# Relative positions: a sum on VectorE, or an accumulating read begun by POOL

## The chip, the cores and the metric

The kernel runs on one core of one Trainium2 chip. The metric is the device time of one execution in microseconds. The engines are PE (TensorE), DVE (VectorE), ACT (ScalarE), POOL (GpSimd) and SP (SyncE, which here only issues DMAs).

## The reference

The program is a small vision tower on 16 images: a noisy patch embedding, attention with relative positions, a mixture of 8 experts with two chosen per token, a plain self attention and a second mixture. The change lies in the attention. Per image there are 64 tokens and 8 heads of 64:

```python
a = einsum('bnqh,bnkh->bnqk', q, k) * scale
pos_scores = einsum('bnqh,nvh->bnqv', q, emb) * scale
a = a + relative_causal_reshape(pos_scores)   # row q reads its v shifted by q
a = softmax(a + mask, axis=-1)                # mask: -1000 above the diagonal
```

## The kernel before, in words

The 1024 tokens are handled in NT = 8 tiles of 128 rows, each of two images. For a tile PE computes, for 8 heads, the key scores (64 columns a head) and the position scores (64 a head) into two PSUM banks (line 722). ACT copies the position half to `pos_sb` (line 434) and the key half to `score` (line 438).

The shift by the row number is done by DRAM. SP writes `pos_sb` to `rel_dram` in rows of 1024 numbers, where each head has 64 position scores and 64 constant mask values (`write_rel`, line 242), and reads it back with a row step of 1023, so that each row comes back one place further on (`read_rel`, line 208). The mask values are written once, from `pads` (line 231). There are NREL = 4 buffers in DRAM and in SBUF, so a tile's write waits until the read four tiles earlier has landed. The read is two transfers, one for each half of the partitions, each with its own place in DRAM. SP's queue has them in a fixed order: write 0, write 1, read 0, write 2, read 1, write 3, read 2, read 3, write 4, write 5, read 4, and so on.

VectorE then adds `rel_sb` to `score` (`add_rel`, line 1115), takes the row maximum (line 1120) and subtracts it (line 1124). ACT takes the exponential in place (line 444), VectorE the row sum (line 1129) and its reciprocal (line 1133), and POOL multiplies the tile by it (line 331). PE turns the tile (line 761), ACT copies it (line 478), PE multiplies by the values (line 794), ACT copies the heads (line 493), PE applies the output weights (line 773), and VectorE adds the residual (line 1174) and takes norm statistics.

Each engine's order is written out by hand, with semaphores between engines. In one turn of VectorE's loop (line 1161) stand: add of tile t+1, row sum of t, maximum of t+1, reciprocal of t, shift of t+1, residual and statistics of t-3. POOL's loop (line 326) has one multiplication per tile, and behind it some norm work. PE's projections of the second half of the tokens run until about 50 us beside the scores of tiles 2 to 6, and the first expert's products follow the attention.

Of the kernel before, what the change touches and what calls it, by code (L numbers as in the profile page):

```python
# [19 lines left out]
ALU = mybir.AluOpType  # L20
# [39 lines left out]
def tower(nc, x_cols, tok_w, tok_eps, qkv_w, pos_w, small, consts, moe0, moe0_b1, moe0_b2, moe1, rel_dram, comb_dram, out):  # L60
# [5 lines left out]
             "ln_stats", "ln_moments", "ln_eps", "ln_rstd", "ln_out",  # L66
             "turned", "xt_hi", "xt_lo", "qkv_w_hi", "qkv_w_lo",
             "qkv_full", "q_ready", "k_ready", "k_ready_dve", "v_ready", "v_ready_act", "emb_full", "emb_ready",
             "scores_full", "pos_ready", "qk_ready", "rel_added", "row_max", "shifted", "probs", "prob_sum",
             "prob_rsum", "normed", "probs_turned", "probs_t", "heads_full", "heads_t", "mixed_full", "h1_ready",  # L70
             "gate_w_hi", "gate_w_lo", "router_full", "router", "share", "shared", "combT_full", "combT", "comb_out",
             "w_hi", "w_lo", "p1_full", "silu", "h_hi", "h_hi_act", "h_lo", "y_full", "y_scaled", "acc", "acc_start",
# [7 lines left out]
    with ExitStack() as ctx:  # L80
# [59 lines left out]
        with ExitStack() as att:  # L140
            k_emb = sb(att, "k_emb", NP, B + 1, L)
            v_sb = sb(att, "v_sb", NT, HEADS * HD)
            score = sb(att, "score", NS, NP, 2, L)
            probs_t = sb(att, "probs_t", 2, NP, P)
            heads_t = sb(att, "heads_t", 3, NP, P)
            q_sb = sb(att, "q_sb", NP, B, L)
            qw_hi = sb(att, "qw_hi", 3 * HEADS * HD, dt=F32R)
            qw_lo = sb(att, "qw_lo", 3 * HEADS * HD, dt=F32R)
            qw = sb(att, "qw", 3 * HEADS * HD)
            pw = sb(att, "pw", HEADS * HD)  # L150
            pos_sb = sb(att, "pos_sb", NREL, 2 * NP, L)
            rel_sb = sb(att, "rel_sb", NREL, 2 * NP, L)
            pads = sb(att, "pads", 2 * NP, L)
            srow = sb(att, "srow", 3, NT, 8)

# [43 lines left out]
        block = ctx.enter_context(nc.Block())  # L199


        def read_rel(sp, t):
            n, k = t % NREL, t // NREL
            sp.wait_ge(S["rel_out", n], 16 * (k + 1))
            if k:
                sp.wait_ge(S["rel_added"], t - NREL + 1)
            for n2 in range(2):
                sp.dma_start(rel_sb[n2 * L:(n2 + 1) * L, n],
                             bass.AP(tensor=rel_dram.tensor, offset=n * P * 1024 + n2 * L * 1024 + L - 1,
                                     ap=[[1024 - 1, L], [2 * L, 2 * NP], [1, L]])).then_inc(S["rel_in", n], 16)  # L210

        @block.sync
        def _(sp):
            sp.dma_start(eps[:], tok_eps).then_inc(S["in_eps"], 16)
            sp.dma_start(tw[:, 0:2], tok_w[:, 0:2]).then_inc(S["in_tok_w0"], 16)
            sp.dma_start(x_in[:, 0], x_cols[:, 0]).then_inc(S["in_x0"], 16)
            sp.dma_start(tw[:, 2:4], tok_w[:, 2:4]).then_inc(S["in_tok_w1"], 16)
            sp.dma_start(x_in[:, 1], x_cols[:, 1]).then_inc(S["in_x1"], 16)
            sp.dma_start(cst[:], consts).then_inc(S["in_consts"], 16)
            sp.dma_start(pw[0:FREQS], pos_w).then_inc(S["in_pos"], 16)  # L220
            sp.dma_start(sml[:], small).then_inc(S["in_small"], 16)
            sp.dma_start(qw[:], qkv_w).then_inc(S["in_qkv"], 16)

            for e in range(2):
                sp.dma_start(raw[e][:], moe0[e]).then_inc(S["in_raw", e], 16)
                sp.dma_start(b1[e][:], moe0_b1[e]).then_inc(S["in_b1", e], 16)
                sp.dma_start(b2s[e][:], moe0_b2[e]).then_inc(S["in_b2", e], 16)

            sp.wait_ge(S["pads_made"], 1)
            for n in range(NREL):  # L230
                sp.dma_start(bass.AP(tensor=rel_dram.tensor, offset=n * P * 1024 + L, ap=[[1024, P], [2 * L, 2 * NP], [1, L]]),
                             pads[:]).then_inc(S["pads_out"], 16)
            sp.dma_start(m1[:], moe1).then_inc(S["in_moe1"], 16)
            sp.wait_ge(S["pads_out"], 16 * NREL)


            def write_rel(t):
                n, k = t % NREL, t // NREL
                sp.wait_ge(S["pos_ready"], t + 1)
                if k:  # L240
                    sp.wait_ge(S["rel_in", n], 32 * k)
                sp.dma_start(bass.AP(tensor=rel_dram.tensor, offset=n * P * 1024, ap=[[1024, P], [2 * L, 2 * NP], [1, L]]),
                             pos_sb[:, n]).then_inc(S["rel_out", n], 16)

            write_rel(0)
            for t in range(1, NREL):
                write_rel(t)
                read_rel(sp, t - 1)
            read_rel(sp, NREL - 1)
            write_rel(NREL)  # L250
            for t in range(NREL + 1, NT):
                write_rel(t)
                read_rel(sp, t - 1)
            read_rel(sp, NT - 1)


            for e in (2, 3):
                sp.wait_ge(S["w_lo"], e - 1)
                sp.dma_start(raw[e % 2][:], moe0[e]).then_inc(S["in_raw", e % 2], 16)
            sp.wait_ge(S["combT"], 1)  # L260
            sp.dma_start(comb_dram, comb_t[0:NT * E0]).then_inc(S["comb_out"], 16)
            sp.wait_ge(S["comb_out"], 16)
            for e in range(E0):
                if e >= 2:
                    sp.wait_ge(S["silu"], 8 * (e - 1))
                    sp.dma_start(b1[e % 2][:], moe0_b1[e]).then_inc(S["in_b1", e % 2], 16)
                    if 4 <= e + 1 < E0:
                        sp.wait_ge(S["w_lo"], e)
                        sp.dma_start(raw[(e + 1) % 2][:], moe0[e + 1]).then_inc(S["in_raw", (e + 1) % 2], 16)
                    sp.wait_ge(S["y_scaled"], 2 + 2 * (e - 1))  # L270
                    sp.dma_start(b2s[e % 2][:], moe0_b2[e]).then_inc(S["in_b2", e % 2], 16)
                sp.dma_start(comb_bc[e % 2][:], bass.AP(tensor=comb_dram.tensor, offset=e * TOK, ap=[[0, P], [1, TOK]]))\
                    .then_inc(S["in_comb", e % 2], 16)

            out_v = out.rearrange("(t b) l x -> (b l) t x", b=2)
            for c in range(2):
                sp.wait_ge(S["h4_ready"], c + 1)
                sp.dma_start(out_v[:, c * TH:(c + 1) * TH], h_a[:, c * TH:(c + 1) * TH]).then_inc(S["out_done"], 16)
            sp.wait_ge(S["out_done"], 32)
# [3 lines left out]
        def _(pool):  # L283
# [39 lines left out]
            for e in range(2):  # L323
                low_weights(e, e)

            for t in range(NT):
                a = score[:, t % NS].rearrange("p n b j -> p (n b) j")
                if t == 7:
                    rstd_of(1, 0)
                pool.wait_ge(S["prob_rsum"], t + 1)  # L330
                pool.tensor_tensor(a, a, srow[:, 2, t].unsqueeze(2).broadcast_to([P, 8, L]), ALU.mult)\  # L331
                    .then_inc(S["normed"], 1)
# [57 lines left out]
        def _(act):  # L390
# [37 lines left out]
            def copy_scores(t):  # L428

                both = banks[:, 2 * (t % 2):2 * (t % 2) + 2].rearrange("p b (n s j) -> p b n s j", n=NP, s=2)  # L430
                act.wait_ge(S["scores_full"], t + 1)
                if t >= NREL:
                    act.wait_ge(S["rel_out", t % NREL], 16 * (t // NREL))
                act.activation(pos_sb[:, t % NREL].rearrange("p (b n) c -> p b n c", b=2), both[:, :, :, 1], ACT.Copy)\
                    .then_inc(S["pos_ready"], 1)
                if t >= NS:
                    act.wait_ge(S["probs_turned"], t - NS + 1)
                act.activation(score[:, t % NS].rearrange("p n b j -> p b n j"), both[:, :, :, 0], ACT.Copy)\
                    .then_inc(S["qk_ready"], 1)
# [572 lines left out]
        def _(dve):  # L1012
# [96 lines left out]
            def probs_of(t):  # L1109
                return score[:, t % NS].rearrange("p n b j -> p (n b) j")  # L1110

            def add_rel(t):
                dve.wait_ge(S["qk_ready"], t + 1)
                dve.wait_ge(S["rel_in", t % NREL], 32 * (t // NREL + 1))
                dve.tensor_tensor(score[:, t % NS], score[:, t % NS], rel_sb[:, t % NREL].rearrange("p (b n) j -> p n b j", b=2),  # L1115
                                  ALU.add).then_inc(S["rel_added"], 1)

            def row_max(t):
                dve.wait_ge(S["rel_added"], t + 1)
                dve.reduce_max(srow[:, 0, t], probs_of(t), AX.X).then_inc(S["row_max"], 1)  # L1120

            def shift(t):
# [22 lines left out]
            copy_v(0)  # L1145
            turned_lo(1, 4, slice(HALF, TOK))
            for t in range(2):
                add_rel(t)
                row_max(t)
                shift(t)  # L1150
            row_sum(0)
            row_recip(0)
            add_rel(2)
            row_max(2)
            shift(2)
            copy_v(1)
# [2 lines left out]

            dve.wait_ge(S["out_bias"], NT)  # L1160
            for t in range(1, NT + 3):
                if 3 <= t + 1 < NT:
                    add_rel(t + 1)
                if t < NT:
                    row_sum(t)
                if 3 <= t + 1 < NT:
# [279 lines left out]
```

## Time and profile before

| | us |
|---|---|
| median of 3 runs | 225.62 (225.59 to 225.71) |
| profiled execution | 225.42 |
| its span | 223.6 |
| PE busy | 206.2 (92%) |
| DVE busy | 158.2 (71%) |
| ACT busy | 132.3 (59%) |
| POOL busy | 80.0 (36%) |
| DMA queue of SP, share of 16 engines | 30.7% |

The span is what the trace covers; the profiled execution's own time also holds what lies around it. Busy time does not count issuing a DMA or waiting. PE's granted clock is full in every slice of the span.

### The profile page before, as it was taken

What the parts mean: (1) busy time and instruction counts of PE and PEld (TensorE: products, weight loads), DVE (VectorE), ACT (ScalarE), POOL (GpSimd) and SP (SyncE); (2) the same over time, 40 slices, a digit from 0 to 9 for tenths busy, and PEclk for the clock granted to TensorE, in tenths of its full rate; (3) what the DMA queues carried; (4) which work ended last, traced back from release to release, by engine and by line L of the source; (5) the groups of instructions that cost most, each with busy time, mean ns of one, the idle gap of its engine ahead of it and who ended that gap; (6) DMA issues with size and microseconds to landing.
All of it is one profiled execution on the core that took longest, in us unless ns stands there. A gap on an engine that the chain in (4) does not pass through costs nothing.

```text
span 223.6 us, 4363 instructions
## 1 busy us (share of the span) xinstructions
PE 206.2 (92%) x1543; PEld 158.1 (71%) x1543; DVE 158.2 (71%) x364; ACT 132.3 (59%) x233; POOL 80.0 (36%) x81
## 2 busy tenths in 40 slices
PE   7998999998657999999999999999999889789993
PEld 2456686866656888788888888888888566279973
DVE  4467573676998679977777777777786867894323
ACT  5257557877557588676767676767662332554520
POOL 0006981025246020953535353535342404470000
PEclk9999999999999999999999999999999999999999
DMA  5999506956770000143313223320200000000003
GB/s 158 318 360 292 217 0 125 202 101 143 145 235 0 3 0 3 48 148 75 115 64 127 99 90 74 114 93 2 89 7 0 0 4 0 0 3 0 0 3 94
DMA packets 28066, 19.84 MB, mean 89 GB/s; under 512 B 23696, under 2 KB 25040, under 8 KB 27920
## 3 DMA queue, kind: packets, MB, share of 16 engines
q1 hardware_dynamic: 28048, 19.61, 30.7%
q8 instruction: 11, 0.18, 0.3%
q14 instruction: 7, 0.06, 0.1%
HBM read 15.90 MB, written 3.70 MB: 88 GB/s over the span
## 4 chain that ended last, share of the span: by engine, by line
PE 71%; DVE 15%; ACT 4%; DMA 4%; POOL 2%; issue 2%; SPq 0%; DVEq 0%
PE banks L612 17%; PE banks L614 16%; PE banks L613 16%; PE banks L626 3%; PE banks L964 3%; PE banks L636 2%; DMA rel_dram<-pos_sb 2%; PE banks L722 2%; PE banks L620 2%; PE banks L986 2%; DMA rel_sb<-rel_dram 2%; DVE score L1115 1%; PE banks L773 1%; PE banks L866 1%; DVE xn L1083 1%
## 5 line engine op out<-in xcount | busy, mean ns | idle before, releaser
L505 ACT ACTIVATE banks<-banks,b 128x512 f32<-128x512 f32 x64 | 40.3, 661 | 16.8 <-PE banks L614 14.5
L1185 DVE TENSOR_TENSOR hid_lo<-banks,hid_hi 128x512 fp32r<-128x512 f32 x64 | 40.9, 679 | 0.0
L1194 DVE CAST hid_hi<-banks 128x512 fp32r<-128x512 f32 x32 | 21.9, 685 | 15.3 <-ACT banks L505 15.3
L320 POOL TENSOR_TENSOR w_lo<-raw,w_hi 128x1024 fp32r<-128x1024 f32 x8 | 19.1, 2399 | 25.1 <-ACT w_hi L516 24.4
L338 POOL TENSOR_TENSOR acc<-acc,scaled 128x512 f32<-128x512 f32 x15 | 19.4, 1293 | 18.3 <-DVE scaled L1234 18.1
L612 PE MATMUL banks<-xt_hi,w_hi 128*128 128x512 f32 x64 | 25.7, 401 | 0.0
L614 PE MATMUL banks<-xt_hi,w_lo 128*128 128x512 f32 x64 | 25.5, 398 | 0.0
L612 PE MATMUL banks<-hid_hi,w_hi 128*128 128x512 f32 x64 | 25.3, 396 | 0.0
L614 PE MATMUL banks<-hid_hi,w_lo 128*128 128x512 f32 x64 | 25.3, 396 | 0.0
L613 PE MATMUL banks<-hid_lo,w_hi 128*128 128x512 f32 x64 | 25.3, 395 | 0.0
L613 PE MATMUL banks<-xt_lo,w_hi 128*128 128x512 f32 x64 | 25.2, 394 | 0.0
L626 PE MATMUL banks<-idle 128*128 128x512 bf16 x74 | 20.6, 425 | 1.2 <-DVE idle L1021 1.2
L331 POOL TENSOR_TENSOR score<-score,srow 128x512 f32<-128x512 f32 x8 | 11.0, 1376 | 25.3 <-DVE srow L1133 25.3
L510 ACT ACTIVATE hid_hi<-banks 128x512 fp32r<-128x512 f32 x32 | 19.4, 607 | 0.0
L626 PEld LDWEIGHTS banks<-idle 128*128 128x128 bf16 x74 | 7.7, 109 | 9.9 <-issue 3.8
L612 PEld LDWEIGHTS banks<-xt_hi,w_hi 128*128 128x128 f32 x64 | 12.0, 188 | 3.2 <-DVE hid_lo L1185 0.3
L613 PEld LDWEIGHTS banks<-hid_lo,w_hi 128*128 128x128 f32 x64 | 12.0, 188 | 2.9
L614 PEld LDWEIGHTS banks<-hid_hi,w_lo 128*128 128x128 f32 x64 | 12.0, 188 | 2.9
L612 PEld LDWEIGHTS banks<-hid_hi,w_hi 128*128 128x128 f32 x64 | 12.0, 188 | 2.9
L614 PEld LDWEIGHTS banks<-xt_hi,w_lo 128*128 128x128 f32 x64 | 12.0, 188 | 2.9
L613 PEld LDWEIGHTS banks<-xt_lo,w_hi 128*128 128x128 f32 x64 | 12.0, 188 | 2.8
L1234 DVE SCALAR_TENSOR_TENSOR scaled<-banks,b2s,comb_bc 128x512 f32<-128x512 f32 x16 | 11.8, 741 | 2.8 <-PE banks L614 1.9
(203 smaller groups left out, 422.4 us busy)
## 6 DMA issues: line engine op xcount, KB each, us to landing
raw<-moe SPq DMA_DIRECT2D x8, 512.0 KB, 5.1
comb_bc<-comb_dram SPq DMA_DIRECT2D x8, 512.0 KB, 4.1
m<-moe SPq DMA_DIRECT2D x1, 2060.0 KB, 8.5
rel_dram<-pos_sb SPq DMA_DIRECT2D x8, 256.0 KB, 3.4
rel_sb<-rel_dram SPq DMA_DIRECT2D x16, 128.0 KB, 3.4
x_in<-x_cols SPq DMA_DIRECT2D x2, 512.0 KB, 6.4
rel_dram<-pads SPq DMA_DIRECT2D x4, 256.0 KB, 6.9
qw<-qkv_w SPq DMA_DIRECT2D x1, 768.0 KB, 8.9
```

The costliest lines, as they stand in the source:

```text
L320: pool.tensor_tensor(w_lo[j][:], raw[j][:], w_hi[j][:].bitcast(F32), ALU.subtract)\
L331: pool.tensor_tensor(a, a, srow[:, 2, t].unsqueeze(2).broadcast_to([P, 8, L]), ALU.mult)\
L338: pool.tensor_tensor(acc[:, c], acc[:, c], scaled[:, c], ALU.add).then_inc(S["acc"], 1)
L505: act.activation(bank[ft][:], bank[ft][:], ACT.Silu, bias=b1[j][:, ft:ft + 1]).then_inc(S["silu"], 1)
L510: act.activation(hid_hi[:, c, ft - 1], bank[ft - 1][:], ACT.Copy).then_inc(S["h_hi_act"], 1)
L612: mm(out_, l_hi, r_hi, start=start, stop=False)
L613: mm(out_, l_hi, r_lo, start=False, stop=False)
L614: return mm(out_, l_lo, r_hi, start=False, stop=stop)
L626: mm(bank[b][:], idle[:, 0:P], idle[:], start=True, stop=True)
L1185: dve.tensor_tensor(hid_lo[:, c, ft], bank[ft][:], hid_hi[:, c, ft].bitcast(F32), ALU.subtract)\
L1194: dve.tensor_copy(hid_hi[:, c, 2 * pair + 1], bank[2 * pair + 1][:]).then_inc(S["h_hi"], 1)
L1234: dve.scalar_tensor_tensor(out=scaled[:, c], in0=bank[6 + c][:], scalar=b2s[j][:], in1=comb_bc[j][:, c * HALF:(c + 1) * HALF], op0=ALU.add ...
```

## The change

The read back now adds to `score` in SBUF, and is one transfer for all 128 partitions, begun by POOL. For this the second half's rows in DRAM start 64 numbers earlier (`n2 * L * 1023`), so that one row step of 1023 fits all partitions; the writes of positions and of mask values become two transfers each, and still come from SP. `rel_sb`, VectorE's `add_rel` and the semaphore `rel_added` are gone. A transfer waits for the key scores of its tile (`qk_ready`) and for both halves of the write; the row maximum waits for the transfer. `pos_sb` has its heads in the order in which the transfer wants them. POOL issues the transfers of tiles 0 to 3 ahead of its loop, and that of tile t+3 at the head of turn t.

```diff
-        def read_rel(sp, t):
-            n, k = t % NREL, t // NREL
-            sp.wait_ge(S["rel_out", n], 16 * (k + 1))
-            if k:
-                sp.wait_ge(S["rel_added"], t - NREL + 1)
-            for n2 in range(2):
-                sp.dma_start(rel_sb[n2 * L:(n2 + 1) * L, n],
-                             bass.AP(tensor=rel_dram.tensor, offset=n * P * 1024 + n2 * L * 1024 + L - 1,
-                                     ap=[[1024 - 1, L], [2 * L, 2 * NP], [1, L]])).then_inc(S["rel_in", n], 16)
...
+            def rel_rows(n, n2, mask):
+
+                return bass.AP(tensor=rel_dram.tensor, offset=n * P * 1024 + n2 * L * 1023 + mask * L,
+                               ap=[[1024, L], [2 * L, 2 * NP], [1, L]])
+
             for n in range(NREL):
-                sp.dma_start(bass.AP(tensor=rel_dram.tensor, offset=n * P * 1024 + L, ap=[[1024, P], [2 * L, 2 * NP], [1, L]]),
-                             pads[:]).then_inc(S["pads_out"], 16)
+                for n2 in range(2):
+                    sp.dma_start(rel_rows(n, n2, 1), pads[n2 * L:(n2 + 1) * L]).then_inc(S["pads_out"], 16)
...
             def write_rel(t):
                 n, k = t % NREL, t // NREL
                 sp.wait_ge(S["pos_ready"], t + 1)
                 if k:
-                    sp.wait_ge(S["rel_in", n], 32 * k)
-                sp.dma_start(bass.AP(tensor=rel_dram.tensor, offset=n * P * 1024, ap=[[1024, P], [2 * L, 2 * NP], [1, L]]),
-                             pos_sb[:, n]).then_inc(S["rel_out", n], 16)
...
+                    sp.wait_ge(S["rel_in", n], 16 * k)
+                for n2 in range(2):
+                    sp.dma_start(rel_rows(n, n2, 0), pos_sb[n2 * L:(n2 + 1) * L, n]).then_inc(S["rel_out", n], 16)
+
+            for t in range(NT):
                 write_rel(t)
...
+            def add_rel(t):
+
+                n, k = t % NREL, t // NREL
+                pool.wait_ge(S["qk_ready"], t + 1)
+                pool.wait_ge(S["rel_out", n], 32 * (k + 1))
+                pool.dma_start(score[:, t % NS].rearrange("p n b j -> p (n b) j"),
+                               bass.AP(tensor=rel_dram.tensor, offset=n * P * 1024 + L - 1,
+                                       ap=[[1024 - 1, P], [2 * L, 2 * NP], [1, L]]), accum_op=ALU.add)\
+                    .then_inc(S["rel_in", n], 16)
+
+            for t in range(NREL):
+                add_rel(t)
             for t in range(NT):
                 a = score[:, t % NS].rearrange("p n b j -> p (n b) j")
+                if 1 <= t <= NT - NREL:
+                    add_rel(t + NREL - 1)
...
-                act.activation(pos_sb[:, t % NREL].rearrange("p (b n) c -> p b n c", b=2), both[:, :, :, 1], ACT.Copy)\
+                act.activation(pos_sb[:, t % NREL].rearrange("p (n b) c -> p b n c", b=2), both[:, :, :, 1], ACT.Copy)\
...
-            def add_rel(t):
-                dve.wait_ge(S["qk_ready"], t + 1)
-                dve.wait_ge(S["rel_in", t % NREL], 32 * (t // NREL + 1))
-                dve.tensor_tensor(score[:, t % NS], score[:, t % NS], rel_sb[:, t % NREL].rearrange("p (b n) j -> p n b j", b=2),
-                                  ALU.add).then_inc(S["rel_added"], 1)
-
             def row_max(t):
-                dve.wait_ge(S["rel_added"], t + 1)
+                dve.wait_ge(S["rel_in", t % NREL], 16 * (t // NREL + 1))
```

## Rows read from the trace of the kernel before

**Rows 1.** The page, part 1: engine, busy us, share of the span, instructions.

```profile
PE 206.2 (92%) x1543; PEld 158.1 (71%) x1543; DVE 158.2 (71%) x364; ACT 132.3 (59%) x233; POOL 80.0 (36%) x81
```

**Rows 2.** Busy time by stretches; the last columns are granted clock, DMA share, GB/s.

```profile
core 0: us, PE busy (x) PEld busy (x) DVE busy (x) ACT busy (x) POOL busy (x), PEclk, DMA share, GB/s
...
56.00:68.00 12.00, 7.92 (x159) 6.96 (x160) 11.79 (x29) 6.61 (x16) 4.32 (x3) 1.00 0.71 175
```

**Rows 3.** Chain of waits, 45 to 72 us: start, duration, what.

```profile
46.34 0.61 ACT pos_sb L434
46.97 4.71 DMA rel_dram<-pos_sb
51.70 0.61 SPq L208
...
52.36 3.50 DMA rel_sb<-rel_dram
...
55.96 0.69 DVE score L1115
...
57.24 0.59 DVE srow L1120
...
59.23 0.78 DVE score L1115
...
62.59 0.79 DVE score L1115
...
65.96 0.79 DVE score L1115
...
67.34 0.59 DVE srow L1120
...
68.12 1.44 POOL score L331
...
70.87 1.03 POOL score L331
```

**Rows 4.** Groups by line, 36 to 80 us, VectorE and POOL.

```profile
L1115 DVE TENSOR_TENSOR score<-score,rel_sb 128x512 f32<-128x512 f32 x8 | 5.7, 716 | 5.0 <-DMA rel_sb<-rel_dram 4.8
...
L1139 DVE COPY v_sb<-banks 128x512 f32<-128x512 f32 x3 | 2.1, 692 | 0.6 <-PE banks L614 0.6
...
L331 POOL TENSOR_TENSOR score<-score,srow 128x512 f32<-128x512 f32 x8 | 11.0, 1376 | 25.3 <-DVE srow L1133 25.3
```

**Rows 5.** SP's writes and reads: ns min/median/max, then us to landing.

```profile
L242 SPq DMA_DIRECT2D rel_dram<-pos_sb x8: 513/546/974, 33.7 to 55.8; - x8
...
DMA to landing us min/median/max: 2.9/3.4/4.7
...
L208 SPq DMA_DIRECT2D rel_sb<-rel_dram x16: 573/630/1442, 36.6 to 60.4; - x16
...
DMA to landing us min/median/max: 2.8/3.4/4.4
```

**Rows 6.** SP's DMA issues in order of time: start, us, what.

```profile
9.37 8.18 SPq L231 DMA_DIRECT2D rel_dram<-pads  x4
...
33.67 1.42 SPq L242 DMA_DIRECT2D rel_dram<-pos_sb  x2
36.59 1.30 SPq L208 DMA_DIRECT2D rel_sb<-rel_dram  x2
```

**Rows 7.** POOL in order of time, and the page's group of its 128x1024 operation.

```profile
29.54 4.73 POOL L320 TENSOR_TENSOR w_lo<-raw,w_hi 128x1024 fp32r<-128x1024 f32 x2 [0.64 <-ACT w_hi L457]
46.64 1.39 POOL L331 TENSOR_TENSOR score<-score,srow 128x512 f32<-128x512 f32 x1 [12.37 <-DVE srow L1133]
...
L320 POOL TENSOR_TENSOR w_lo<-raw,w_hi 128x1024 fp32r<-128x1024 f32 x8 | 19.1, 2399 | 25.1 <-ACT w_hi L516 24.4
```

**Rows 8.** Who waited for whom, 30 to 80 us: total, times, longest.

```profile
PEld banks L761 <- POOL score L331: 6.6, 7, 1.6
```

**Rows 9.** VectorE in order of time, its copies of v.

```profile
49.14 1.40 DVE L1139 COPY v_sb<-banks 128x512 f32<-128x512 f32 x2 [0.57 <-PE banks L614]
```

More of the change, by code:

```diff
@@ L68, in tower @@
              "qkv_full", "q_ready", "k_ready", "k_ready_dve", "v_ready", "v_ready_act", "emb_full", "emb_ready",
-             "scores_full", "pos_ready", "qk_ready", "rel_added", "row_max", "shifted", "probs", "prob_sum",
+             "scores_full", "pos_ready", "qk_ready", "row_max", "shifted", "probs", "prob_sum",
              "prob_rsum", "normed", "probs_turned", "probs_t", "heads_full", "heads_t", "mixed_full", "h1_ready",
@@ L151, in tower @@
             pos_sb = sb(att, "pos_sb", NREL, 2 * NP, L)
-            rel_sb = sb(att, "rel_sb", NREL, 2 * NP, L)
             pads = sb(att, "pads", 2 * NP, L)
@@ L229, in _ @@
             sp.wait_ge(S["pads_made"], 1)
+            def rel_rows(n, n2, mask):
+                return bass.AP(tensor=rel_dram.tensor, offset=n * P * 1024 + n2 * L * 1023 + mask * L,
+                               ap=[[1024, L], [2 * L, 2 * NP], [1, L]])
             for n in range(NREL):
-                sp.dma_start(bass.AP(tensor=rel_dram.tensor, offset=n * P * 1024 + L, ap=[[1024, P], [2 * L, 2 * NP], [1, L]]),
-                             pads[:]).then_inc(S["pads_out"], 16)
+                for n2 in range(2):
+                    sp.dma_start(rel_rows(n, n2, 1), pads[n2 * L:(n2 + 1) * L]).then_inc(S["pads_out"], 16)
             sp.dma_start(m1[:], moe1).then_inc(S["in_moe1"], 16)
-            sp.wait_ge(S["pads_out"], 16 * NREL)
+            sp.wait_ge(S["pads_out"], 32 * NREL)
             def write_rel(t):
@@ L240, in write_rel @@
                 if k:
-                    sp.wait_ge(S["rel_in", n], 32 * k)
-                sp.dma_start(bass.AP(tensor=rel_dram.tensor, offset=n * P * 1024, ap=[[1024, P], [2 * L, 2 * NP], [1, L]]),
-                             pos_sb[:, n]).then_inc(S["rel_out", n], 16)
-            write_rel(0)
-            for t in range(1, NREL):
-                write_rel(t)
[L248 to L254, printed above, removed]
+                    sp.wait_ge(S["rel_in", n], 16 * k)
+                for n2 in range(2):
+                    sp.dma_start(rel_rows(n, n2, 0), pos_sb[n2 * L:(n2 + 1) * L, n]).then_inc(S["rel_out", n], 16)
+            for t in range(NT):
+                write_rel(t)
             for e in (2, 3):
@@ L432, in copy_scores @@
                 if t >= NREL:
-                    act.wait_ge(S["rel_out", t % NREL], 16 * (t // NREL))
-                act.activation(pos_sb[:, t % NREL].rearrange("p (b n) c -> p b n c", b=2), both[:, :, :, 1], ACT.Copy)\
+                    act.wait_ge(S["rel_out", t % NREL], 32 * (t // NREL))
+                act.activation(pos_sb[:, t % NREL].rearrange("p (n b) c -> p b n c", b=2), both[:, :, :, 1], ACT.Copy)\
                     .then_inc(S["pos_ready"], 1)
@@ L1147, in _ @@
             for t in range(2):
-                add_rel(t)
                 row_max(t)
@@ L1152, in _ @@
             row_recip(0)
-            add_rel(2)
             row_max(2)
@@ L1161, in _ @@
             for t in range(1, NT + 3):
-                if 3 <= t + 1 < NT:
-                    add_rel(t + 1)
                 if t < NT:
```

## The prediction

> **What bounds the kernel now.** I read the page's busy shares first [rows 1]: PE is busy for 92% of the span, so over the whole span VectorE (71%) and POOL (36%) look harmless. An average hides the stage that the change touches, so next comes the table by stretches [rows 2]: between 56 and 68 us VectorE is busy for 11.79 of 12.00 us, PE for 7.92, POOL for 4.32. The attention's second half is bound by VectorE, not by PE. The chain of waits [rows 3] shows what feeds it. It leaves PE with tile 4's copy of position scores at 46.34, runs through the write to DRAM (46.97, 4.71 us), the read back (issued 51.70, landed 55.87) and the sum at 55.96, and then stays on VectorE: add, row sum, row maximum, reciprocal, shift and the two short norm operations. The sum opens at 55.96, 59.23, 62.59 and 65.96, so a tile takes 3.36 us, and the sum takes 0.78 of it. In the chain tile 4's row maximum starts at 57.24 and tile 7's at 67.34, and at 68.12 POOL takes over. What follows tile 7's maximum (shift, exponential, normalising on POOL at 70.87, turning, heads) goes on into the experts without slack, so I measure the change by when tile 7's maximum can start: a microsecond there is a microsecond at the end.
>
> **What the change removes.** Eight sums of 716 ns, 5.7 us of VectorE [rows 4]. The first four lie where VectorE also waits (4.8 us of waiting for the read back over two of them [rows 4]), so they give little; the last four are on the chain, 0.7 to 0.8 each. If the data were always there, a tile would need 3.36 - 0.78 = 2.58 us. Also gone are 16 read issues on SP, median 630 ns [rows 5], 10 us of SP's queue. SP now only writes, with two issues a tile where there was one of 546 ns, so tile 0 is as ready as before, and tile 4's write, which waits for ACT's copy at 46.34 and not for SP, still goes out at 46.97 and lands at 51.70 [rows 3]. I add nothing for its second issue: landing ran from 2.9 to 4.7 us for a write [rows 5], and 4.71 is already the high end. The four pad transfers become eight of half the size at 9.4 to 17.6 us; nothing in this stage waits for them, since the first position write is at 33.67 [rows 6]. Their cost is 0, from the 16 us between; were it to pass 16 us it would push tile 0. ACT's copy has the same 128x512 elements in another order: 0.
>
> **What it adds.** Eight transfers begun by POOL, each of 128 x 8 runs of 256 B, that add to what stands in SBUF. Two costs count: G, the time for which POOL is held by one, and L, from then until it has landed. No row has a transfer begun by POOL, so G has to be bounded. From below: SP is held for 0.55 us by a transfer of the same 1024 runs (546 ns, L242 [rows 5]). From above: POOL spends 2.40 us on a 128x1024 operation [rows 7], 2.34 ns a column. If a run costs it one such step, the 1024 runs take 2.4 us; if the two reads (DRAM and old value) and the write of each run are made one after another, three passes, 7.2 us. Between these I take the fixed 0.55 plus one pass of 2.40 = 2.95 us, because the one-pass row is the nearest: the same engine, the same count. L: a half transfer begun by SP lands 3.4 us after its issue (2.8 to 4.4) [rows 5], of which 0.6 is the issue; the whole has twice the bytes and a second stream to read, so I take 3.4 from POOL's end, with 2.2 (2.8 less 0.6) and 5.5 (4.4, and 256 KB more at the 246 GB/s that 175 GB/s at a share of 0.71 means, 1.1 us [rows 2]) as ends.
>
> POOL's order decides the rest. It issues the adds of tiles 0 to 3, then normalises tile 0, then add 4, normalise 1, add 5, normalise 2, add 6, normalise 3, add 7, normalise 4. Each add waits for its write to DRAM, and behind it waits the normalising of a tile whose sum is ready, and behind that PE, which already waits 6.6 us for POOL's normalising [rows 8]. With G = 2.95 the adds start at 36.6 (where the read of tile 0 was issued [rows 6]; POOL is free since 34.3 [rows 7]) and end no sooner than 36.6 + 4 x 2.95 = 48.4; normalising tile 0 (46.64 before [rows 7]) ends at 49.8. Add 4 can't start before its write has landed at 51.70. From there four adds and three normalisings of 1.44 stand in line: 51.70 + 4 x 2.95 + 3 x 1.44 = 67.82; plus L 3.4 = 71.2 for tile 7's maximum. Before it was 67.34, so the stage ends **3.9 us later**. POOL needs 2.95 + 1.44 = 4.39 us a tile where VectorE needed 3.36: the work taken off VectorE is overtaken by the queue that it now waits for. The profiled execution of before took 225.42 us (span 223.6 and 1.8 around it), which gives 229.3; the median of the runs is 0.2 higher, 225.62, so **229.5 us**.
>
> The turning point follows: 51.70 + 4G + 4.32 + L = 67.34 gives G = 1.98 at L = 3.4 (2.3 at L 2.2, 1.5 at L 5.5). Above about 3.4 us the four first adds and tile 0's normalising end after 51.70, and each further microsecond of G then costs 8 us, not 4.
>
> The page of the Trainium skill "DMA: Bandwidth & Descriptors", section "Anatomy of one DMA — SWDGE (gpsimd) path", speaks against my G: generating descriptors is "small, variable", and many can be emitted before it shows; its fit of 2.0 us plus bytes over 436 GB/s would put all of G + L at 2.6 us for these 256 KB. By that the sum comes out as in rival 1. No row of before shows it either way.
>
> Another page, "SBUF — State Buffer", section "SBUF: two separate sides", says that VectorE's copies in a two-port mode keep POOL from writing descriptors. The copies here are those of v, 692 ns each [rows 4], and come from PSUM; with both at 49.14 [rows 9] while POOL waits for tile 4's write they would cost nothing, and if each held an add up, 1.4 us.
>
> **Rivals.**
> 1. *Faster: POOL's issue is short (G under 1.7), VectorE stays the bound.* For it: SP issues the same runs in 0.55 us, and POOL is idle for 25.3 us before its normalisings [rows 4]. With G = 0.55 add 4 lands at 51.70 + 0.55 + 3.4 = 55.65; from tile 4's to tile 7's maximum 3 x 2.58 = 7.74: 63.4, 3.9 us sooner, 221.7. With G = 1.44 (a normalising): 51.70 + 5.76 + 4.32 + 3.4 = 65.2, 2.1 sooner, 223.5. Against it: the one-pass row.
> 2. *Much slower: several passes.* G = 4.8 (two passes; the accumulate reads two streams). Adds 0 to 3 end at 55.8, normalise 0 at 57.2, then 4 x 4.8 + 3 x 1.44 + 3.4: 84.1, 16.8 later, 242.4. At 7.2 it would be 36 us later. It starts to decide at G = 3.4 and ties all of attention, tile 0 included, to POOL. PE was at clock 1.00 in the stage [rows 2]; longer gaps might lower it, which no row prices. Against it: POOL would have to handle each run slower than a column of 128 numbers.
> 3. *No change.* G near 2.0, so that POOL's queue and the saved sums cancel; a narrow place, or the issue runs beside POOL's normalising (G hidden) but L is near 5.5: add 4 lands at 57.8 and tile 7's maximum at 65.5 is 1.8 sooner, so even that is no tie.
> 4. *The DMA engines become the bound.* Each tile moves 256 KB twice now (1.1 us each way at full share) and three streams after, 3.2 us a tile, under 3.36. The share was 0.71 in 56 to 68 [rows 2]; the engines alone don't decide, so this stays inside L.
>
> **How the numbers follow.** Forecast (G 2.1 to 3.7, slower by 0.5 to 8 us): 0.40. Rival 2: 0.20. Rival 1: 0.33. Rival 3: 0.07. So slower by over 0.2% 0.60, within 0.2% 0.07, faster 0.33; 0.2% (0.45 us) is about what this kernel's runs can tell from no change. The forecast's own range is 226 to 234. The one that holds 8 in 10 takes in rival 1 down to 221.8 and rival 2 up to two passes, 242; above that stands most of what is left out.
>
> **What would show it.** POOL's queue: eight transfers with a time each; near 3 us is the forecast, under 1.5 rival 1, above 4 rival 2. The page by stretches: VectorE under 80% busy from 56 to 68 with its idle time ending on the DMA into score, POOL nearly full; in rival 1 VectorE stays above 95% at 2.6 us a tile. The maxima of tiles 4 and 7 should start near 58 and 71. I am wrong if add 4 does not wait for write 4 (it would then stand behind adds 0 to 3), or if tile 7's maximum moves and the end does not.

## The result, and the profile after

The changed kernel takes 228.16 us (median of 4 runs, 227.28 to 230.09) against 225.61 for the kernel before, timed beside it: ratio 1.0138, 95% interval 1.0108 to 1.0167, so 2.5 us slower (the median difference) where 3.9 were forecast. Some executions of a kernel fall into a slower state: every ratio here leaves them out, the medians and ranges do not. The profiled execution took 228.36 us, its span 226.5.

The page of the changed kernel: first the busy shares, then POOL's transfers as a group, then the issues with their size and the median microseconds from issue to landing, then its queue's packets.

```profile
PE 207.4 (92%) x1538; PEld 160.7 (71%) x1543; DVE 153.6 (68%) x356; ACT 133.0 (59%) x233; POOL 91.1 (40%) x89
...
L317 POOL DMA_DIRECT2D score<-rel_dram x8 | 12.9, 1670 | 12.8 <-DMA rel_dram<-pos_sb 12.8
...
rel_dram<-pos_sb SPq DMA_DIRECT2D x16, 128.0 KB, 3.6
score<-rel_dram POOLq DMA_DIRECT2D x8, 256.0 KB, 6.0
...
q0 software_dynamic: 8320, 2.10, 10.8%
```

POOL is held for 1.67 us on average by a transfer (1.55 where nothing disturbs it), not 2.95. But a transfer lands 6.0 us after its issue, where a half read took 3.4 [rows 5], and the writes have a median of 3.6. The table by stretches answers to [rows 2]:

```profile
core 0: us, PE busy (x) PEld busy (x) DVE busy (x) ACT busy (x) POOL busy (x), PEclk, DMA share, GB/s
...
56.00:68.00 12.00, 8.75 (x176) 7.86 (x168) 7.45 (x19) 6.38 (x14) 6.90 (x7) 0.86 1.35 201
68.00:72.00 4.00, 2.99 (x36) 2.77 (x40) 3.20 (x10) 2.40 (x5) 2.40 (x2) 0.69 0.00 0
```

VectorE fell from 11.79 to 7.45 us busy of 12.00; POOL rose from 4.32 to 6.90 and is far from full. PE's granted clock, 1.00 before, is 0.86 here and 0.69 in the next 4 us. The DMA column rose from 0.71 to 1.35 (it adds the packet times of the queues, 86.9% for POOL's and 46.9% for SP's, so it can pass 1). Who waited, 30 to 80 us (total, times, longest):

```profile
POOL score L317 <- DMA rel_dram<-pos_sb: 12.8, 6, 3.3
DVE srow L1114 <- DMA score<-rel_dram: 11.3, 5, 5.9
```

POOL waits 12.8 us for the writes to DRAM, VectorE 11.3 us for the transfers (it waited 4.8 us for the reads before [rows 4]). The chain of waits, which answers to [rows 3]:

```profile
52.25 0.49 ACT pos_sb L434
...
52.76 0.51 SPq L237
...
53.31 4.76 DMA rel_dram<-pos_sb
...
58.58 8.04 DMA score<-rel_dram
...
66.64 0.69 DVE srow L1114
...
67.52 1.45 POOL score L331
...
69.71 1.72 PE banks L773 x8
...
73.29 0.89 PE banks L773 x8
...
81.44 0.59 ACT hid_hi L510
```

The chain no longer enters VectorE at tile 4. It enters with tile 6: its positions are copied at 52.25, the write takes 4.76 us, the adding transfer 8.04 us, and tile 6's maximum starts at 66.64. The maxima of tiles 4 to 7 start at 57.67, 61.14, 66.64 and 69.36; in VectorE's order of time before they start at 57.16, 60.53, 63.90 and 67.26 (a row of the chain [rows 3] begins only where the one ahead of it ends, at 57.24 and 67.34). So tile 4 loses 0.5 us, tile 5 0.6, tile 6 2.7 and tile 7 2.1. The last row is the first copy of the expert's hidden values. Before it was

```profile
78.57 0.59 ACT hid_hi L510
```

which is 11.3 us after tile 7's maximum, and now it is 12.1 us after. The 2.9 us by which this row moved, the same as the profiled execution's 228.36 - 225.42, are 2.1 before tile 7's maximum and 0.8 after it. The 0.8 are there already at POOL's last normalising, which started 3.6 us after that maximum before (70.84) and starts 4.4 us after it now:

```profile
72.39 0.23 POOL L277 TENSOR_SCALAR var_eps<-mv 128x4 f32<-128x4 f32 x1 [0.72 <-DVE mv L1073]
...
73.73 1.03 POOL L331 TENSOR_TENSOR score<-score,srow 128x512 f32<-128x512 f32 x1
```

POOL sits idle for 0.72 us for the norm statistics, these wait for PE's product of the chain row at 69.71, and its eight steps take 1.72 us at a granted clock of 0.50 (70 to 72 us), where the same eight take 0.89 at 73.29, at a clock of 1.00.

One more thing is in POOL's and VectorE's order of time:

```profile
51.88 1.56 POOL L317 DMA_DIRECT2D score<-rel_dram  x1 [2.25 <-DMA rel_dram<-pos_sb]
52.83 1.68 POOL L331 TENSOR_TENSOR score<-score,srow 128x512 f32<-128x512 f32 x1
54.35 1.68 POOL L317 DMA_DIRECT2D score<-rel_dram  x1
...
62.18 1.59 POOL L317 DMA_DIRECT2D score<-rel_dram  x1 [0.96 <-DMA rel_dram<-pos_sb]
```

```profile
53.67 1.40 DVE L1118 TENSOR_TENSOR score<-score,srow 128x512 f32<-128x512 f32 x1
```

Tile 1's normalising (at 51.53 us in the trace of before) runs from 52.83 to 54.51, behind tile 4's transfer, and VectorE's subtraction of tile 3's maximum, 0.69 us elsewhere, takes 1.40: it ends 0.56 us after the normalising ends.

### The profile page after: what moved, and what is told of

Same layout as the page of the kernel before. It is cut to its first block, busy times and chain, and to the rows that moved or that the text cites. A ratio compares the mean times of both kernels' runs of the same rounds, so it can differ in the third digit from the quotient of the medians.

```text
span 226.5 us, 4350 instructions
## 1 busy us (share of the span) xinstructions
PE 207.4 (92%) x1538; PEld 160.7 (71%) x1543; DVE 153.6 (68%) x356; ACT 133.0 (59%) x233; POOL 91.1 (40%) x89
## 3 DMA queue, kind: packets, MB, share of 16 engines
q0 software_dynamic: 8320, 2.10, 10.8%
## 4 chain that ended last, share of the span: by engine, by line
PE 73%; DVE 10%; DMA 8%; ACT 4%; issue 2%; POOL 1%; SPq 1%; DVEq 0%; POOLq 0%
PE banks L612 17%; PE banks L614 17%; PE banks L613 16%; DMA score<-rel_dram 4%; PE banks L964 3%; PE banks L722 3%; PE banks L636 2%; PE banks L773 2%; DMA x_in<-x_cols 2%; DMA rel_dram<-pos_sb 2%; PE banks L620 2%; PE banks L986 2%; PE banks L866 1%; DVE xn L1083 1%; PE banks L761 1%
## 5 line engine op out<-in xcount | busy, mean ns | idle before, releaser
L626 PE MATMUL banks<-idle 128*128 128x512 bf16 x69 | 18.4, 409 | 1.7 <-DVE idle L1021 1.2
L317 POOL DMA_DIRECT2D score<-rel_dram x8 | 12.9, 1670 | 12.8 <-DMA rel_dram<-pos_sb 12.8
```

The lines of the kernel that those rows point to most:

```text
L317: pool.dma_start(score[:, t % NS].rearrange("p n b j -> p (n b) j"), bass.AP(tensor=rel_dram.tensor, offset=n * P * 1024 + L - 1, ap=[[102 ...
L626: mm(bank[b][:], idle[:, 0:P], idle[:], start=True, stop=True)
```

## The experiments

All ratios are to the kernel before, timed on the same chip. Four theories were open: A, the late landing of transfers begun by POOL sets the end; B, the raw weights of experts 2 and 3, which SP now sends at 59.1 us instead of 61.05, lie beside tile 6's transfer; C, POOL's queue: normalisings behind waiting transfers, and what they do to VectorE and PE; D, PE's clock, which goes with any of them.

**Layout and split writes alone: sp_plain.** Against the changed kernel (the read has SP's place of the kernel before):

```diff
-                pool.dma_start(score[:, t % NS].rearrange("p n b j -> p (n b) j"), ..., accum_op=ALU.add)
+                sp.dma_start(rel_sb[:, n], ...)
+                dve.tensor_tensor(probs_of(t), probs_of(t), rel_sb[:, t % NREL], ALU.add)
```

> The layout and the two half writes of the changed kernel, but the read back is a plain one issued by SP, one for a tile, in the order of the kernel before, and VectorE does the sum. Theory A (the loss comes from the transfer begun by POOL and what it does to landing times): within 0.5 us of the kernel before, 225.6. Rival (the split writes and the new row order cost it, since tile 6's write landed after 4.76 us): near 227.

Measured: 225.14 us, ratio 0.9997 (0.9982 to 1.0011). The layout, the eight pad transfers and the second write issue cost nothing that can be told. The rival is out. SP sends the raw weights at 59.29 us here, nearly as early as in the changed kernel, and loses nothing by it; no adding transfer is in flight there.

**Transfer by POOL, sum by VectorE: plain_pool.**

```diff
-                pool.dma_start(score[:, t % NS]..., accum_op=ALU.add)
+                if k:
+                    pool.wait_ge(S["rel_added"], t - NREL + 1)
+                pool.dma_start(rel_sb[:, n], ...)
```

> The changed kernel, but POOL's transfer is a plain read into rel_sb, and VectorE does the sum as before. Tells POOL's issue from the accumulating. Theory A1 (adding to SBUF is what lands late): POOL is held for 1.5 us all the same, landing falls from 6.0 to about 4.5 us, VectorE is full again and the time is 226 to 227. Rival A2 (descriptors made by POOL land late, whatever they do): landing stays near 6 us, VectorE's 0.7 us a tile comes on top, 229 to 231.

Measured: 227.45 us, ratio 1.0106 (1.0086 to 1.0126).

```profile
L320 POOL DMA_DIRECT2D rel_sb<-rel_dram x8 | 7.5, 934 | 15.3 <-DMA rel_dram<-pos_sb 8.7
...
rel_sb<-rel_dram POOLq DMA_DIRECT2D x8, 256.0 KB, 3.8
```

A plain read holds POOL for 0.93 us (A1 had 1.5) and lands after 3.8 (4.5). A1 is right that adding is what lands late, yet its time is missed: the kernel is 2.3 us slower than sp_plain (225.14), though the data lands only 0.5 us later at the median (3.3 us there, 3.8 here) and VectorE does the same work. The trace shows where. The maxima of tiles 4 to 7 start at 57.64, 61.25, 65.83 and 69.19, so 0.5, 0.7, 1.9 and 1.9 us later than in the trace of before, and the first copy of hidden values comes 1.9 us later (80.51). Two of VectorE's operations with two SBUF inputs are much longer, and each ends half a microsecond after one of POOL's:

```profile
53.20 1.05 POOL L334 TENSOR_TENSOR score<-score,srow 128x512 f32<-128x512 f32 x1
54.18 0.92 POOL L320 DMA_DIRECT2D rel_sb<-rel_dram  x1
...
63.70 1.05 POOL L334 TENSOR_TENSOR score<-score,srow 128x512 f32<-128x512 f32 x1
```

```profile
53.92 1.74 DVE L1126 TENSOR_TENSOR score<-score,srow 128x512 f32<-128x512 f32 x1
...
63.32 1.99 DVE L1118 TENSOR_TENSOR score<-score,rel_sb 128x512 f32<-128x512 f32 x1
```

The subtraction at 53.92 ends at 55.66, 0.56 after POOL's transfer ended at 55.10; the sum at 63.32 ends at 65.31, 0.56 after the normalising that ended at 64.75. The second costs 1.2 us where VectorE is the bound: it is the step from tile 5's maximum to tile 6's. The first costs VectorE nothing, since behind it VectorE still waits 0.33 us for tile 4's read, which POOL issued at 52.25 where SP had issued it at 51.70. So having POOL begin the transfers costs 1.1% by itself, and the adding on top of it, with eight sums saved, another 0.3% (1.0138 against 1.0106, with intervals that overlap: adding instead of reading made no difference that can be told).

**The weights held back: raw_late.**

```diff
+            for n in range(NREL):
+                sp.wait_ge(S["rel_in", n], 16 * (NT // NREL))
             for e in (2, 3):
                 sp.wait_ge(S["w_lo"], e - 1)
```

> The changed kernel with SP holding back the raw weights of experts 2 and 3 until all eight adding transfers have landed. Theory B (tile 6's transfer took 8.0 us because 2 x 512 KB of weights went out at 59.1 us beside it): tile 6 lands in about 6 us, its maximum starts near 64.6 instead of 66.6, tile 7's is then bound by its own landing near 68, 1 to 1.5 us gained, 227. Rival (8.0 us comes from POOL's own queue): no change, 228.2.

Measured: 226.83 us, ratio 1.0071 (1.0055 to 1.0088). That is 0.7% better than the change's 1.0138, and the two intervals don't overlap. The trace is of an execution of 228.34 us, 1.5 us above the median, and tile 7's maximum came at 69.72 in it, no sooner. But tile 6's transfer landed in 5.2 us, not 8.0, as B said (the longest landing left, 7.4 us, is of tile 1's transfer, issued at 38.5). What took the gain away in this execution is another thing:

```profile
60.34 1.56 POOL L319 DMA_DIRECT2D score<-rel_dram  x1 [3.06 <-DMA rel_dram<-pos_sb]
...
62.58 1.95 POOL L319 DMA_DIRECT2D score<-rel_dram  x1
```

```profile
62.17 2.95 DVE L1120 TENSOR_TENSOR score<-score,srow 128x512 f32<-128x512 f32 x1
```

Tile 6's write took up to 6.4 us, so its transfer went out 1.8 us later than in the changed kernel, and VectorE's subtraction for tile 5 was held until 65.12, beside POOL's transfer and normalising. Theory B's landing is shown; how the typical executions, of 226.6 to 226.8 us, run is not on record.

**POOL's order: mult_first.**

```diff
-                if 1 <= t <= NT - NREL:
-                    add_rel(t + NREL - 1)
...
                     .then_inc(S["normed"], 1)
+                if 1 <= t <= NT - NREL:
+                    add_rel(t + NREL - 1)
```

> The changed kernel with POOL issuing the transfer of tile t+3 behind the normalising of tile t instead of ahead of it. Theory A (the chain runs through the transfers, not through POOL's normalising): tile 4's transfer goes out 1.5 us later, and the time is 0 to 1.5 us longer. Rival C (what is lost is the normalising that stands behind a waiting transfer, and PE's gaps and clock with it): normalising of tile 1 at 51.6 instead of 52.8, shorter gaps on PE, 227 or less.

Measured: 229.91 us, ratio 1.0203 (1.0144 to 1.0263). Tile 4's transfer went out at 53.99 instead of 51.88 and its maximum started at 60.32 instead of 57.67. C in this form is out: of the two that stand in line, the transfer is the one that can't wait. The two intervals overlap, so whether this order is slower than the change's can't be told.

**Idle products for PE's clock: busy.**

```diff
+                if 5 <= t <= NT:
+                    pe.wait_ge(S["qk_ready"], NT - 1)
+                    keep_busy(5, 0)
                 if 1 <= t <= NT:
                     pe.wait_ge(S["normed"], t)
```

> The changed kernel with five idle products (128x512) on PE in each of the turns 5 to 8, ahead of the wait for POOL's normalising. Theory D (some 0.9 us of the loss is PE's clock, which was granted at half in 69 to 73 us after a gap): clock 1.00 in 68 to 74, 0.5 to 1 us gained, 227.4 or less, less spread between runs. Rival (PE at half clock lies beside the waits and costs nothing): 228.2, or worse where the products stand in the way.

Measured: 229.28 us, ratio 1.0162 (1.0132 to 1.0192), no gain. In two of its runs the mean clock was 1.00 and they took 228.6 and 228.3 us, so full clock didn't make up for what the products and the new wait for tile 6's scores hold up. Its trace is of the longest of its executions (232.82 us) and is not read here. What the lower clock costs the changed kernel stays at the 0.8 us read from its trace; this run didn't isolate it, but the traces of no_mult and raw_late bear it out: with a clock of 1.00 in 68 to 72 us their last normalising starts 3.6 us after tile 7's maximum, as before the change, and not 4.4. And of the changed kernel's four executions the one with the highest mean clock (0.997) took 227.28 us, still 1.7 above the median of before; the others (0.985, 0.984, 0.978) took 228.36, 227.95 and 230.09.

**POOL with little to normalise: no_mult.**

```diff
-                pool.tensor_tensor(a, a, ...)
+                if 1 <= t <= 4:
+                    pool.tensor_tensor(a[:, 0:1], a[:, 0:1], srow[:, 2, t, 0:1]..., ALU.mult).then_inc(S["normed"], 1)
+                    continue
```

> The changed kernel with POOL's normalising of tiles 1 to 4 cut to one head of eight (the other seven heads stay unnormalised, so this leaves work out), so POOL has little beside its transfers. Theory A (the landing of the transfers sets the end): rows maxima of tiles 4 to 7 come as late as with the whole normalising, 0 to 1 us gained. Rival C (POOL's load and its port shared with VectorE set it): the subtraction of tile 3's maximum takes 0.69 us again in place of 1.40, and 2 us or more are gained.

Measured: 227.69 us, ratio 1.0100 (1.0070 to 1.0129). 0.5 us less by the medians, 0.4% with intervals that overlap, as A had it. The subtractions of tiles 3 to 7 are back at 0.69 us (tile 2's, beside the whole normalising of tile 0, takes 1.09). The longest landing is still 8.0 us, of tile 6, and tiles 6 and 7 have their maxima at 66.84 and 69.56. So tile 6's late maximum needs neither the whole normalising nor the held subtraction.

**Half the runs: half_runs.**

```diff
-                pool.dma_start(score[...], bass.AP(..., ap=[[1024 - 1, P], [2 * L, 2 * NP], [1, L]]), accum_op=ALU.add)
+                pool.dma_start(score[...][:, 0:NP], bass.AP(..., ap=[[1024 - 1, P], [2 * L, NP], [1, L]]), accum_op=ALU.add)
```

> The changed kernel with each adding transfer cut to four of the eight heads (512 runs of 256 B; the positions of the other four are left out). The price of a run on POOL and in landing: if POOL's 1.56 us is all per run, 0.8 us; if it is fixed, 1.5. Landing 6.0 us: about 4.2 if it goes by runs beyond a fixed 2.4, above 5.5 if it is fixed.

Measured: one run, 228.2 us.

```profile
L317 POOL DMA_DIRECT2D score<-rel_dram x8 | 11.0, 1381 | 14.7 <-DMA rel_dram<-pos_sb 14.7
...
score<-rel_dram POOLq DMA_DIRECT2D x8, 128.0 KB, 4.3
```

```profile
63.56 1.30 POOL L317 DMA_DIRECT2D score<-rel_dram  x1 [3.30 <-DMA rel_dram<-pos_sb]
64.38 2.55 POOL L331 TENSOR_TENSOR score<-score,srow 128x512 f32<-128x512 f32 x2
```

```profile
64.07 3.42 DVE L1118 TENSOR_TENSOR score<-score,srow 128x512 f32<-128x512 f32 x1
```

The undisturbed hold is 1.29 us against 1.55: as an estimate, by a line through the two, 0.5 ns a run over 1.0 us. Landing goes from 6.0 to 4.3 us, by the same kind of estimate 3.3 ns a run over 2.6 us (runs and bytes were halved together, so this doesn't tell the price of a run from that of its bytes). And in its one run the kernel isn't faster. Theory A alone can't explain that. VectorE's subtraction for tile 6 starts at 64.07 and ends at 67.49, 3.42 us, 0.56 after POOL's pair of normalisings (64.38 to 66.93) that had stood behind tile 7's transfer. Where the data comes sooner, VectorE arrives at its two-input operation just when POOL empties its queue, and waits there. This part of C is right, for this one execution.

**The transfer where it is hidden: hybrid, hybrid2, hybrid67, hybrid6, beside sp_plain2.** The base is sp_plain; tiles 5 and 6 (or 6 and 7, or 6) are added by POOL, with a semaphore of their own. The first part of the diff is POOL's, the second VectorE's:

```diff
                 pool.tensor_tensor(a, a, ...).then_inc(S["normed"], 1)
+                if t + 4 in (5, 6):
+                    add_rel(t + 4)
...
             def add_rel(t):
+                if t in (5, 6):
+                    return
```

> The layout of the changed kernel with reads by SP and VectorE's sum as in the kernel before for tiles 0 to 4 and 7; tiles 5 and 6 alone are added by POOL's transfer, begun behind the normalising of tiles 1 and 2. VectorE is the bound there, so it saves two sums of 0.7 us. Theory E (the transfer is worth it only where its 6 us are hidden and nothing on POOL stands behind it): 0.5 to 1.4 us faster than the kernel before, 224.5. Rival (the transfers hold up POOL's normalising and VectorE's two-input operations by as much): within 0.4 us of it or slower.

> The same kernel as sp_plain, beside the hybrids on one chip: plain reads by SP, one for a tile, VectorE's sum for all eight. Both theories: 225.1, at most 0.2% off the kernel before.

> The same kernel as hybrid (tiles 5 and 6 added by POOL's transfer). Theory E (two sums of VectorE are saved where it is the bound): 0.3 us or more below sp_plain2. Rival (in hybrid's trace tile 7's maximum started at 66.14 us against 66.11 in sp_plain's, since tile 4's read landed 1.2 us later beside the first adding transfer: it gives the saving back): the same as sp_plain2 within 0.2 us.

> As hybrid, but tiles 6 and 7 are the ones added by POOL's transfer, so that no adding transfer lies beside the read of tile 4. Theory E: tile 4's maximum stays at 55.9 us as in sp_plain, tiles 6 and 7 save 0.7 us each if landed by 61.5 and 64.5, 1 us below sp_plain2, 224.1. Rival: tile 7's write lands at 59.5 and the transfer 5.5 us later, at 65 or after, which leaves 0.7 us or less.

> As hybrid, but only tile 6 is added by POOL's transfer. Theory E: one saved sum, 0.5 to 0.7 us below sp_plain2. Rival (POOL's normalising of tile 3 starts 1.4 us later behind the transfer and that gives it back): no gain.

| kernel | us | ratio (interval) | landing of the adding transfers, us |
|---|---|---|---|
| sp_plain2 | 224.74 | 0.9968 (0.9953 to 0.9982) | none |
| hybrid | 224.53 | 0.9971 (0.9948 to 0.9994) | 5.0, 6.0 |
| hybrid2 | 224.09 | 0.9944 (0.9924 to 0.9963) | 5.1, 5.6 |
| hybrid67 | 225.77 | 1.0019 (1.0002 to 1.0035) | 6.9, 8.3 |
| hybrid6 | 225.34 | 1.0000 (0.9983 to 1.0018) | 5.3 |

All but hybrid were timed beside each other; hybrid was timed with other kernels. Twice, adding tiles 5 and 6 is faster than the kernel before, by 0.3 and 0.6%, and it is the best version found: 224.1 us. But sp_plain2, the kernel of sp_plain again, is itself 0.3% faster than before when timed beside these, more than the 0.2% that was expected, where sp_plain had been level; so a difference of 0.3% between kernels that were not timed together means little. Against sp_plain2, timed beside it, hybrid2 gains 0.65 us by the medians; the intervals of the ratios overlap, but seven of hybrid2's nine executions are below the fastest of sp_plain2's twelve (224.39). That is the worth of adding tiles 5 and 6: 0.3%. hybrid2's trace has the mechanism and its price (VectorE's sum for tile 4, then the maxima of tiles 5, 6 and 7):

```profile
54.83 1.72 DVE L1134 TENSOR_TENSOR score<-score,rel_sb 128x512 f32<-128x512 f32 x1 [0.56 <-DMA rel_sb<-rel_dram]
...
59.76 0.68 DVE L1141 TENSOR_REDUCE srow<-score 128x8 f32<-128x512 f32 x1
...
62.46 0.68 DVE L1141 TENSOR_REDUCE srow<-score 128x8 f32<-128x512 f32 x1
...
65.83 0.67 DVE L1141 TENSOR_REDUCE srow<-score 128x8 f32<-128x512 f32 x1
```

Tiles 5 and 6 take 2.69 and 2.70 us from maximum to maximum, tile 7, with a sum, 3.37: two sums saved. Tile 4's sum takes 1.72 us instead of 0.89 in sp_plain2, beside POOL's normalising that stood behind the transfer, so tile 4's maximum is at 57.07 against 56.19. Tile 7's is at 65.83 against 66.48: of two sums 0.65 us is left, which is the difference of the medians. In hybrid67 the two transfers go out at 57.30 and 60.29, beside the weights that SP sends at 57.66, and land after 6.9 and 8.3 us: this is the 8.04 of the changed kernel again, in a kernel with one adding transfer in flight before it. In hybrid2 the weights go out at 60.08, and the transfers of 53.14 and 56.81 take 5.1 and 5.6. So hybrid67's rival held, by more than it said. hybrid6's rival held too: tile 5's sum takes 1.62 us beside POOL, and PE's clock is 0.70 in 60 to 64 us (0.59 in hybrid67, 1.00 in hybrid2), so the one saved sum is given back, and more: 225.34 us against sp_plain2's 224.74.

## Why the prediction was right or wrong

The sign, and the place where the time is lost, were right: tile 7's maximum came later than before, by 2.1 us where 3.9 were worked out, at 69.36 (forecast 71), tile 4's at 57.67 (forecast near 58), and the rest of the kernel passed it on, with 0.8 us of PE's clock on top. The measured time lies in the range. The working behind it was wrong in its main term, and that the forecast came as near as it did is luck: a hold of POOL that was 1.4 us too long, four times over, made up for a landing and a write that were taken too short.

- *What is removed.* Right: layout, pads and split writes cost nothing (sp_plain, 0.9997), and a tile without its sum takes 2.7 us (2.58 forecast). Misread: the two waits of 4.8 us for the read back were not both in the first four tiles; one, of 1.34 us, was ahead of tile 4's sum, so of the last four sums only three were wholly on the bound.
- *G.* Taken at 2.95 us, measured 1.55. The nearest row misled: by the estimate from half_runs 1024 runs cost POOL 0.5 us, over 1.0 that does not go by runs. The Trainium skill's page "DMA: Bandwidth & Descriptors", section "Anatomy of one DMA — SWDGE (gpsimd) path", was right on this ("small, variable").
- *"Four adds and three normalisings of 1.44 stand in line."* This step failed. Only the first two adds and two normalisings stood in line (51.88 to 57.11). Ahead of tile 6's and tile 7's transfers POOL waited 1.47 and 0.96 us for their writes (12.8 us over all eight), and what set tile 7's maximum was tile 6: write landed 58.07, transfer issued 58.58, 8.04 us to landing, 2.72 us more for tile 7, 69.36. With the measured G my own sum gives 51.70 + 4 x 1.55 + 4.32 + 3.4 = 65.6, a gain of 1.7 us: by it G was under its turning point of 1.98, rival 1 should have come, and the kernel was slower all the same.
- *L.* Taken at 3.4 us from POOL's end. Measured 6.0 from issue, so 4.4 at the median, and for tile 6, on which the chain stands, 8.04, so 6.5, beyond the upper end of 5.5. For tile 4 it was 5.8 from issue, so 4.2 from POOL's end, and its maximum met the forecast because a G too long by 1.4 us covered an L too short by 0.8. The estimate of 2.6 us for G + L by that section of the Trainium skill's page is off by 3.4 at the median: a plain read begun by POOL took 3.8, an adding one 6.0 with 1040 packets (8320 over eight) in place of 80 (640 over eight in plain_pool).
- *"I add nothing" for the writes.* Tile 4's was fine (its transfer went out at 51.88, forecast 51.70). Tile 6's landed at 58.07, where the read that waited for it used to be issued at 56.54, beside transfers in flight. That was not foreseen.
- *Rival 4, that the DMA engines' load stays inside L*, was wrong for tile 6: the DMA column is 1.35 in 56 to 68 us (0.66 in plain_pool, where the same transfers only read), with the raw weights held back tile 6's transfer takes 5.2 us and the kernel is 0.7% faster, and in hybrid67 the transfers beside them take 6.9 and 8.3 us against 5.1 to 5.6.
- *What a waiting transfer does to POOL's queue* was named, and only as a delay of PE. The runs show two more effects: VectorE's two-input operations wait for POOL, and PE's clock fell in two stretches (0.8 us in the trace). Rival 2 had named the clock, without a price.

So the change loses through a sum of parts, none of which is the one that I put first: POOL beginning the transfers (1.1% in plain_pool, with VectorE held up), later landing of what is added, above all tile 6's beside the weights, which eats the saved sums, and PE's clock (0.8 us of the 2.9 of the profiled execution). How these parts share the 2.5 us of the medians stays open, since the runs that take one away let another in, as raw_late's and half_runs' traces show.

## What to carry to other kernels

Before moving a sum from VectorE into a transfer, compare the landing time of the adding transfer (here 6.0 us against 3.8 for a plain one), not its issue, with the slack at each use, and move only the uses whose slack covers it: two tiles of eight gained 0.3% over the same layout without them, all eight lost 1.4%. A transfer that waits in a queue with compute behind it holds up not that compute alone but also, here, the two-input operations of VectorE that meet the burst that follows. Keep large loads that nobody needs yet out of the stretch in which such transfers are in flight.

## What the runs showed of the hardware

- A POOL transfer of 1024 runs of 256 B: 0.93 us of POOL if plain, 1.55 if adding; 1.29 adding with 512 runs. Landing 3.8 us plain, 6.0 adding, 4.3 adding with 512 runs.
- VectorE operations with two SBUF inputs that a normalising of POOL held up ended 0.54 to 0.57 us after it ended, in all thirteen traces that have such a case: shown here are a subtraction of 1.40 us, one of 3.42 and sums of 1.72 and 1.99, all of them 0.69 alone. The Trainium skill's page "SBUF — State Buffer", section "Who interferes with whom", says that such an operation contends with a POOL instruction that reads SBUF, and the trace agrees; it adds, as inferred, that such an operation and the making of descriptors use different interfaces of that port pair. In the changed kernel the trace agrees with this too: the subtractions at 58.39 and 61.85 ran beside a transfer being issued (58.58 and 62.18) and took 0.69. But plain_pool's subtraction at 53.92 ended 0.56 us after a transfer's issue that stood between two normalisings, and raw_late's at 62.17 and half_runs' at 54.28 ended 0.59 and 0.60 us after one; what held these stays open. In the kernel before, each normalising from 54 us to 68 began 0.15 us after a subtraction, and it was POOL's 1.04 us that became 1.44; the next sums of VectorE, at 59.23, 62.59 and 65.96, met its tail and took 0.78 or 0.79.
- PE at half clock: four 128x128 turnings took 0.66 us at full clock and 1.11 at 57.3 us of the changed kernel, where the granted clock of the trace is 0.50 (56 to 58 us), the lower of its two levels (1.2 GHz). Both falls of the clock (56 to 59 and 69 to 73 us) came within 2 us of PE having stood idle for 2.09 and 1.93 us. The length of one idle stretch doesn't decide it: in no_mult the clock stayed at 1.00 behind one of 2.80 us (until 69.21), and in plain_pool it fell at 53 to 54 us, where the idle stretches were 0.69 and 1.50 us.
